# Selective scan: B put on diagonal matrices by ScalarE and multiplied in by TensorE, in place of scaled rows that TensorE transposes

**Profiler page.** How to read it: one execution, slowest core, us unless ns; L and a number is a source line. 1 busy time by engine, 2 the same in 40 slices (tenths; PEclk the granted TensorE clock), 3 DMA queues, 4 the chain that set the end, 5 groups by cost and what they waited for, 6 DMA issues and landing times.

```text
span 977.9 us, 17388 instructions; the slowest of 8 cores (971.8 to 977.9 us)
## 1 busy us (share of the span) xinstructions
PE 837.9 (86%) x6204; PEld 709.6 (73%) x6236; DVE 901.2 (92%) x942; ACT 907.8 (93%) x1720; POOL 698.2 (71%) x428
## 2 busy tenths in 40 slices
PE   2989988884489978997998899899979988997997
PEld 2878777773368876886787678768867876886786
DVE  2899999999799979999999999999999999998997
ACT  1889999999969998999999999999999999999992
POOL 0003000000489999999999999999999999999997
PEclk7786999997679989999999999999999999999999
DMA  8997999991003112211221141123113212111312
GB/s 257 320 337 236 293 322 341 342 343 56 11 33 89 44 44 98 89 52 47 94 86 42 57 136 44 55 90 97 42 46 116 71 54 88 49 40 54 98 54 65
DMA packets 40730, 118.13 MB, mean 121 GB/s; under 512 B 5091, under 2 KB 5091, under 8 KB 33478
## 3 DMA queue, kind: packets, MB, share of 16 engines
q1 hardware_dynamic: 40646, 117.04, 37.2%
HBM read 108.37 MB, written 8.65 MB: 120 GB/s over the span
## 4 chain that ended last, share of the span: by engine, by line
ACT 50%; PE 6%; DVE 2%; issue 2%; POOL 0%; POOLq 0%; DVEq 0%; ACTq 0%
ACT avals L545 24%; ACT bT L539 22%; PE BP L1095 3%; DVE h L891 2%; PE Y L1053 2%; ACT xn L500 2%; PE M L966 1%; ACT delta L525 1%; ACT L527 1%; ACT xnT L512 1%; POOL h L471 0%; PE Y L1072 0%; ACT L523 0%; PE Y L1062 0%; DVE xq L787 0%
## 5 line engine op out<-in xcount | busy, mean ns | idle before, releaser
L471 POOL TENSOR_TENSOR h<-h,crep 128x1024 f32<-128x1024 f32 x256 | 603.2, 2372 | 17.4 <-DVE h L891 7.0
L1095 PE MATMUL BP<-ident,bT 128*128 128x128 f32 x2048 | 325.3, 282 | 59.1 <-DVE h L891 36.1
L539 ACT ACTIVATE bT<-duT,BT 128x512 f32<-128x512 f32 x512 | 359.5, 711 | 8.5 <-PE BP L1095 7.9
L545 ACT ACTIVATE avals<-delta,Aneg 128x512 f32<-128x512 f32 x512 | 357.3, 711 | 0.1
L1095 PEld LDWEIGHTS BP<-ident,bT 128*128 128x128 f32 x2048 | 232.9, 143 | 153.9 <-DVE h L891 80.5
L891 DVE TENSOR_TENSOR_SCAN h<-avals,state,BP 128x512 f32<-128x512 f32 x256 | 309.4, 1261 | 16.9 <-PE BP L1095 14.0
L1053 PE MATMUL Y<-ident,h 128*128 128x128 f32 x2048 | 309.1, 275 | 11.4 <-POOL h L471 11.4
L891 DVE TENSOR_TENSOR_SCAN h<-avals,BP 128x512 f32<-128x512 f32 x256 | 296.6, 1204 | 22.6 <-PE BP L1095 20.9
L1053 PEld LDWEIGHTS Y<-ident,h 128*128 128x128 f32 x2048 | 241.4, 142 | 13.9 <-POOL h L471 13.7
L469 POOL COPY state<-h 128x2 f32<-128x2 f32 x128 | 24.6, 192 | 173.7 <-DVE h L891 172.7
L1032 PEld LDWEIGHTS BP<-xt 128*128 128x128 f32 x426 | 58.1, 208 | 42.9 <-ACT xt L556 42.2
(11 more groups left out here) (168 smaller groups left out, 902.4 us busy)
## 6 DMA issues: line engine op xcount, KB each, us to landing
crep<-c_rows SPq DMA_DIRECT2D x128, 256.0 KB, 3.2
h<-in_L_attn_u SPq DMA_DIRECT2D x24, 1024.0 KB, 10.4
avals<-in_L_attn_u SPq DMA_DIRECT2D x23, 1024.0 KB, 10.5
xt<-in_L_attn_u SPq DMA_DIRECT2D x8, 1024.0 KB, 7.0
duT<-in_L_attn_u SPq DMA_DIRECT2D x8, 1024.0 KB, 10.4
bT<-in_L_attn_u SPq DMA_DIRECT2D x7, 1024.0 KB, 10.6
out<-xt SPq DMA_DIRECT2D x7, 1024.0 KB, 5.8
delta<-in_L_ffn_weight SPq DMA_DIRECT2D x1, 1024.0 KB
```

Of the source, the lines that this page charges most:

```text
L471: g.tensor_tensor(hn, hn, crep[:, step % NCREP].unsqueeze(1).to_broadcast([P, NC // 2, L]), ALU.mult).then_inc(prod_done, 1)
L539: ins = a.activation(bT[:, s % NB, i], duT[:, q, i], ACT.Copy, scale=BT[:, q, i, n:n + 1])
L545: a.activation(avals[:, (K * NS + n) % NA, c], delta[:, q, c], ACT.Exp, scale=Aneg[:, c, n:n + 1]).then_inc(a_ready, 1)
L1095: last = t.transpose(BP[unit % NBP][:, j * P:(j + 1) * P], bT[:, buffer, j, c * P:(c + 1) * P], ident[:, :])
```

**Starting point.**

| what | value |
|---|---|
| time, median of 3 runs | 980.56 us (979.25 to 981.15) |
| span of the profiled execution, slowest core | 977.9 us |
| spans of the 8 cores | 971.8 to 977.9 us |
| PE busy | 837.9 us (86%) |
| PEld busy | 709.6 us (73%) |
| DVE busy | 901.2 us (92%) |
| ACT busy | 907.8 us (93%) |
| POOL busy | 698.2 us (71%) |

**Computes.**

```python
def attn(u, W_x, W_dt, b_dt, log_A, D_param):
    x_dbl = u @ W_x.T
    delta_r, Bm, Cm = split(x_dbl, [64, 64 + 16], axis=-1)
    delta = softplus(delta_r @ W_dt.T + b_dt)
    A = -exp(log_A)
    A_bar = exp(delta[..., None] * A)
    b_el = delta[..., None] * Bm[:, :, None, :] * u[..., None]
    h = associative_scan((a1 * a2, a2 * b1 + b2), (A_bar, b_el), axis=1)
    y = einsum('bldn,bln->bld', h, Cm)
    return y + u * D_param

def ffn(x, weight, bias):       # fake_quant_fp8: per-tensor scale, e4m3 and back
    return einsum('bsd,od->bso', fake_quant_fp8(x), fake_quant_fp8(weight)) + bias

xn = layernorm(x)
x = x + attn(xn, ...) + ffn(xn, ...)
```

**Patch.** ScalarE no longer scales delta times x. For each state and block of 128 positions it scales the 128x128 identity by the column of B, which gives a diagonal matrix, and TensorE multiplies the block of delta times x (the stationary operand) by it, which turns and scales in one product. The matrices lie in a ring of eight states in the place of two of the three former row buffers. The wait for delta times x moves from ScalarE to TensorE, and VectorE waits on the finished products of the chunk before it overwrites delta times x.

```diff
--- before.py
+++ after.py
@@ -19,10 +19,10 @@
 RANK = 64
 BC0 = RANK
 LAG = 3
+ND = 8
 NH = 5
 NBP = 2
 NA = 3
-NB = 3
 NM = 2
 EPS = 1e-5
 FP8_MAX = 448.0
@@ -181,7 +181,8 @@
         dbl = sb("dbl", [P, L])
 
 
-        bT = sb("bT", [P, NB, NC, D])
+        room = sb("room", [P, 3, NC, D])
+        diagB = room[:, 0:2].rearrange("p a b d -> p (a b d)").rearrange("p (s i t) -> p s i t", s=ND, i=NC)
         avals = sb("avals", [P, NA, NC, L])
         h = sb("h", [P, NH, NC, L])
         crep = sb("crep", [P, NCREP, L])
@@ -206,12 +207,12 @@
         scales = sb("scales", [P, 8])
 
 
-        ring = [avals[:, 0], avals[:, 1], h[:, 0], h[:, 1], h[:, 2], duT[:, 1], avals[:, 2], bT[:, 2]]
+        ring = [avals[:, 0], avals[:, 1], h[:, 0], h[:, 1], h[:, 2], duT[:, 1], avals[:, 2], room[:, 2]]
         groups = tiles // GROUP
         scalars = [GROUP - (g not in NO_OWN) for g in range(groups)]
         SC = [sum(scalars[:g]) for g in range(groups + 1)]
         OWN = [g * GROUP - SC[g] for g in range(groups + 1)]
-        flat = [bT[:, j].rearrange("p i d -> p (i d)") for j in range(2)]
+        flat = [room[:, j].rearrange("p i d -> p (i d)") for j in range(2)]
         own_stats = flat[0][:, 0:6 * groups].rearrange("p (t s) -> p t s", s=6)
         squared = flat[0][:, 384:640]
         top_square = flat[0][:, 640:896]
@@ -310,7 +311,7 @@
         shifted = sem("shifted")
         xq_ready = sem("xq_ready")
 
-        bT_ready = sem("bT_ready")
+        diagB_ready = sem("diagB_ready")
         a_ready = sem("a_ready")
         b_ready = sem("b_ready")
         scan_done = sem("scan_done")
@@ -526,19 +527,17 @@
                     if i == NC - 1 and kind != "pro":
                         a.preload_act_table_set("natural_log_exp_and_others")
 
-            def make_bT(Q, q, n, i):
+            def spread_B(Q, q, n, i):
 
                 s = Q * NS + n
                 if i == 0:
-                    wait(act, b_ready, (s - NB + 1) * NC)
+                    wait(act, b_ready, (s - ND + 1) * NC)
                     if n == 0:
                         act.wait_ge(BT_ready, Q + 1)
                         act.wait_ge(BT_scaled, 1)
-                if n == 0:
-                    act.wait_ge(duT_ready, NC * Q + i + 1)
-                ins = a.activation(bT[:, s % NB, i], duT[:, q, i], ACT.Copy, scale=BT[:, q, i, n:n + 1])
+                ins = a.activation(diagB[:, s % ND, i], ident[:, :], ACT.Copy, scale=BT[:, q, i, n:n + 1])
                 if i == NC - 1:
-                    ins.then_inc(bT_ready, 1)
+                    ins.then_inc(diagB_ready, 1)
 
             def decay(K, q, n, c):
 
@@ -625,7 +624,7 @@
             for unit in range(DECAYS_BEFORE, 2 * NC):
                 decay(0, 0, *divmod(unit, NC))
             for i in range(NC):
-                make_bT(0, 0, 0, i)
+                spread_B(0, 0, 0, i)
             for i in range(NC):
                 normalise(1, 1, i)
 
@@ -641,9 +640,9 @@
                             if ahead >= 2 * NC:
                                 decay(K, q, *divmod(local, NC))
                         if n + 1 < NS:
-                            make_bT(K, q, n + 1, c)
+                            spread_B(K, q, n + 1, c)
                         elif kind != "last":
-                            make_bT(K + 1, 1 - q, 0, c)
+                            spread_B(K + 1, 1 - q, 0, c)
                         slot = n * NC + c
                         for name in now(ACT_AT, slot):
                             what, i = parts(name)
@@ -764,7 +763,7 @@
             def times_x(kind, K, Q, q, i):
 
                 bank = take(kind, K, f"turn{i}")
-                wait(dve, bT_ready, (Q - 1) * NS)
+                wait(dve, b_ready, (Q - 1) * NS * NC)
                 v.tensor_tensor(duT[:, q, i], bank[:, :], xn[:, i], ALU.mult).then_inc(duT_ready, 1)
 
             def power(kind, K, Q, q, i):
@@ -1087,13 +1086,15 @@
                 for n in range(NS):
                     for c in range(NC):
                         unit = K * (NS * NC) + n * NC + c
-                        buffer = (K * NS + n) % NB
+                        buffer = (K * NS + n) % ND
                         if c == 0:
-                            pe.wait_ge(bT_ready, K * NS + n + 1)
+                            pe.wait_ge(diagB_ready, K * NS + n + 1)
+                            if n == 0:
+                                pe.wait_ge(duT_ready, NC * K + NC)
                         wait(pe, scan_done, unit - NBP + 1)
                         for j in range(NC):
-                            last = t.transpose(BP[unit % NBP][:, j * P:(j + 1) * P],
-                                               bT[:, buffer, j, c * P:(c + 1) * P], ident[:, :])
+                            last = t.matmul(BP[unit % NBP][:, j * P:(j + 1) * P],
+                                            duT[:, q, j, c * P:(c + 1) * P], diagB[:, buffer, j], start=True, stop=True)
                         last.then_inc(b_ready, 1)
                         slot = n * NC + c
                         if n >= LAG:
```

**Predicted.** TensorE was to bound the loop at 1.64 us a slot, plus 0.02 for bunching: 464 slots +125 us, +114 after the last chunk, first slots +14, tail +2, start 2 earlier; about +128, so 1108 us, range 1082 to 1138.

**After the run.** The kernel now needs 14.1% more time.

| | before | after |
|---|---|---|
| time, median | 979.9 us (978.85 to 981.15) | 1118.51 us (1117.08 to 1119.3) |
| span of the profiled execution, slowest core | 977.9 us | 1116.9 us |

The ratio is 1.141, with a 95% interval of 1.1395 to 1.1427: the changed kernel is slower by 139 us.

What follows compares the result with a forecast made beforehand.

Steps and rivals of the forecast that it cites:

- The price, from add_D: State loop, TensorE: four new fp32 products hold it 0.90 us, as add_D does, against 0.44 for four transposes; 0.46 more a slot.
- The needed time on TensorE: State loop: TensorE's need per slot goes from 1.18 us to 1.64, above VectorE and ScalarE.
- idle time of TensorE: State loop: bunched VectorE work with only two BP banks between the engines adds perhaps 0.02 us a slot.
- the sum itself: State loop, first add_D to last: 464 slots times 0.27 us is +125 us.
- The ends: Outside the 464 slots: first 41 slots +14 us, first rows ready 2 us earlier, tail +2 us.
- The last chunk: End of the loop: it lacks about 11 us of TensorE's work for a next chunk, so +125 becomes +114 us.
- What ScalarE saved: State loop, ScalarE: scaled rows of 512 columns (711 ns) become 128, estimated 300 ns, 0.4 us less a slot.
- The counter-case: State loop: products pass at the transposes' 0.44 us per four, VectorE bounds, about 945 us; chance of faster 0.03.
- the choice of the next limit: State loop: with ScalarE relieved and products as cheap as transposes, VectorE was to bound the loop.
- The pace named for VectorE: State loop: ScalarE's saving alone would hand the pace to VectorE, some 5% below the 1.385 us slot before.

**Why the prediction was right, and where its terms were off.**

**The main cause.** A slot's four 128x128 transposes became four true fp32 products, and these hold TensorE 0.90 us instead of 0.44 us, two records each instead of one. TensorE, which was busy 92% of the time between 400 and 900 us (457.9 us of 500), became the limit of the loop at 99% (496.9 us). Two runs show it from both sides. The changed kernel with transposes put back, and its diagonal matrices still written and waited for, took 976.2 us, 142 us less than with the products. The kernel before, with nothing changed but its transposes into BP made products with the identity, took 1120.3 us, where the changed kernel takes 1118.5 us. The Trainium skill, page "FP8 and Floating Point Precision", section "TensorE Precision Notes", says that a true FP32 product takes four passes through the array. The trace's 0.90 us for four products of 128 columns is 225 ns each; an estimate by that page's four passes, if a pass takes a cycle for each column at the 2.4 GHz that the granted clock of 1.0 stands for, is 213 ns, so the trace agrees roughly with it.

**The price, from add_D.** The prediction took the price of the new product from another instruction of the kernel before that has its exact shape, the product with diagD: 0.90 us for four, where transposes took 0.44. The trace after shows 0.90 again. This step carried the whole forecast, and it held.

**The needed time on TensorE.** It was put at 1.64 us a slot: 0.90 for the products, 0.44 for adding up, 0.30 for the rest. Counted from the start of each TensorE record to the next, over the six full chunks between the first add_D (the product with diagD) of the first chunk and that of the seventh, it was 1.654: 0.908, 0.437 and 0.309. With the waits, a full chunk took 107.2 to 107.6 us from one first add_D to the next, 1.68 us a slot.

**The terms that were too small.** The prediction allowed 0.02 us a slot for idle time of TensorE when VectorE's other work bunches up behind two BP banks, so 1.66 us in all. Measured was 1.678, and the starts of the records split it: 0.024 us idle between sets of instructions, and 1.654 of TensorE's own work. So of the missing 0.018 us a slot some 0.014 was own work, put too low by 1%, and 0.004 was idle time; over 464 slots the two come to 8 us. Another 2 to 3 us come from the sum itself, which multiplied 464 slots by 0.27 us, where its terms give 1.66 less 1.385, 0.275. Together that is the 10 us between the forecast 1108 us and the measured 1118.5 us. That the idle time comes at least in part from bunched VectorE work was seen by moving four VectorE reductions a few slots later: the idle time between sets fell from 9.1 to 6.0 us in the six chunks, and the 464 slots took 764.3 us instead of 767.9 us. Part of the own work is that 48 of the 384 sets of products took 1.00 us in place of 0.90; why stays open.

**The ends.** Forecast were +14 us before the first add_D less 2 for the earlier start, and +2 us at the end; measured +12.6 and +1.3 us. The last chunk lacks the work for a next one: 11 us were allowed for that, and the last period from first add_D to first add_D, 975.5 to 1072.8 us, was indeed 97.3 us, 10 us shorter than the six before it.

**What ScalarE saved.** The prediction estimated 300 ns for the instruction of 128 columns and 0.4 us saved. It takes 388 ns, and holds ScalarE about 0.29 us from start to start, where the full row held it 0.61: 0.32 us saved. The Trainium skill, page "ScalarE: Activation LUTs", section "What ACT_TABLE_LOAD costs", gives 280 ns plus 0.833 ns a column for an activation with one pointer operand, and an overlap of some 93 ns between neighbours; an estimate by that is 387 ns for 128 columns and 707 for 512, and the trace agrees, with 388 and 711 ns. The error moved nothing, as ScalarE, busy 66.5 us in 100, was no longer near the limit.

**The counter-case was priced wrong.** For products as cheap as transposes the prediction named about 945 us, with VectorE as the limit. The changed kernel with transposes put back is that case, and it took 976.2 us. The step that failed is the choice of the next limit: the rows before had GpSimd busy 97.3 us in 100, above VectorE's 95.5, and the prediction left it out. With GpSimd's main instruction cut by a quarter as well, the time fell to 960.0 us; with GpSimd cut in the kernel before, ScalarE left full, it was 972.7 us. The pace named for VectorE was missed too: it was to hold the slot some 5% below that of the kernel before, at 1.32 us, but with both other engines relieved the slot still took 1.345 us, with VectorE busy 97% of the time. So even products as cheap as transposes would have gained under 1% from a fifth less work (391 us busy in 500 in place of 499) on the engine that led the chain of waits.

**What to carry to other kernels.**

Before work is moved to TensorE as a matmul, look for an instruction of the same shape and type in the trace and take its start-to-start time: a transpose through the array and an fp32 product look alike in shape and mean duration (about 275 ns a record), but the product has twice the records and twice the hold, 0.90 us for four in place of 0.44 us. An engine that is busy 92% of a loop can't take a doubling of its main step, and relieving the leader is worth only the gap to the second engine, so list all engines' busy shares in the loop, GpSimd too, before pricing a relief. Where two engines' mean needs are close and only two buffers lie between them, expect more than the larger need: with products in half of the slots and transposes in the others, TensorE's own work was 1.43 us a slot, VectorE's 1.35 us, and a slot of a full chunk took 1.51 us.

**What was not expected of the hardware.**

GpSimd's product over 128x1024 fp32 took 2371 ns and over 128x768 took 1822 ns (both in the changed kernel with transposes put back), 2.1 ns for a column more.

The duration of the products and transposes in the rows does not show the price: a record of a product has 278 ns on average and one of a transpose 273 to 282 ns, with ends that are modelled. Only the number of records and the starts do.
